# The bias as one row spread by a matmul, and the first calls of ScalarE and VectorE in another order

### Which function is being tuned?

```python
h = einsum('bsi,oi->bso', x, W) + b                     # x (8,128,512), W (512,512), b (512,)
h = h + einsum('bsi,bio->bso', x, 2 * mask - 1) * coeff[:, None, None]
y = (silu(h @ W_gate.T) * (h @ W_up.T)) @ W_down.T      # W_gate, W_up (1376,512)
return x + y
```

### What does the change do?

The bias is loaded as one row of 2 KB by GpSimd's queue; before, SyncE loaded it into all 128 partitions. GpSimd fills a row of 128 ones. TensorE multiplies the two (one float32 matmul with one row of contraction) into a PSUM bank, behind nine warming matmuls in place of twelve, and ScalarE copies the bank to the `bias` tile. VectorE's additions wait for that copy. SyncE issues the load of x1 behind those of w2 and w3. ScalarE casts x1 behind the four tiles of `w` and the copy of the bias; VectorE makes the residue of x1 behind the three of `w`, and scales the coefficients after that.

```diff
+        bias_row = at("bias_row", [1, D], o_u)
+        ones = at("ones", [1, P], o_u + 2048)
...
@@ SyncE
-            def load_bias():
-                sp.dma_start(bias[:, :], b_d.partition_broadcast(P)).then_inc(s_bias_in, 16)
             load_x(0)
-            load_x(1)
             load_w(2)
             load_w(3)
+            load_x(1)
             load_coeff()
             load_mask(0)
-            load_bias()
             load_x(2)
@@ GpSimd
+            def load_bias():
+                nc.gpsimd.dma_start(bias_row[:, :], b_d.unsqueeze(0)).then_inc(s_bias_in, 16)
+            def make_ones():
+                nc.gpsimd.memset(ones[:, :], 1.0).then_inc(s_ones, 1)
             clear_warm()
             clear_zeros()
+            load_bias()
+            make_ones()
             make_ident()
@@ ScalarE
+            def take_bias():
+                a.wait_ge(s_spread, 1)
+                nc.scalar.copy(bias[:, :], q[1][:, :]).then_inc(s_bias, 1)
             split_x(0)
-            split_x(1)
             split_w(0)
             split_w(1)
             split_w(2)
             split_w(3)
+            take_bias()
+            split_x(1)
@@ VectorE
             def add_bias(b):          # and evacuate_h(b)
-                v.wait_ge(s_bias_in, 16)
+                v.wait_ge(s_bias, 1)
             split_x(0)
-            split_x(1)
             split_w(0)
             split_w(1)
+            split_w(3)
+            split_x(1)
             scale_coeff()
-            split_w(3)
             make_sign(0, 0)
@@ TensorE
+            def spread_bias():
+                pe.wait_ge(s_ones, 1)
+                pe.wait_ge(s_bias_in, 16)
+                nc.tensor.matmul(q[1][:, :], ones[:, :], bias_row[:, :], start=True, stop=True).then_inc(s_spread, 1)
-            warm_up(12)
+            warm_up(9)
+            spread_bias()
             project_w(0)
```

More of the change, by code:

```diff
@@ L166, in build @@
         s_stored = sem("s_stored")
+        s_bias, s_ones, s_spread = sem("s_bias"), sem("s_ones"), sem("s_spread")
         s_zeros, s_zero, s_ident, s_warm = (sem(n) for n in ("s_zeros", "s_zero", "s_ident", "s_warm"))
```

### What does the profiler show before the change?

One profiled execution on the slowest core, in us unless ns is written; L12 is line 12 of the kernel. 1 busy time (PEld: TensorE's weight loads), 2 busy tenths in 40 slices (PEclk: granted clock), 3 DMA queues, 4 the chain that ended last, 5 costly groups with the idle time before them and its releaser, 6 DMA issues.

```text
span 204.6 us, 2518 instructions
## 1 busy us (share of the span) xinstructions
PE 198.9 (97%) x888; PEld 162.8 (80%) x888; DVE 158.7 (78%) x172; ACT 116.4 (57%) x154; POOL 64.4 (31%) x64
## 2 busy tenths in 40 slices
PE   7899999999999999999999999999999999999994
PEld 5488889888888888888878886888887888888882
DVE  0637799999997725858498699689899978979631
ACT  4570639998787767364756543558357376436000
POOL 2225330004002092845949899620600000000000
PEclk9999999999999999999999999999999999999999
DMA  6899978256341397303223002200000000011232
GB/s 203 304 406 404 404 279 303 84 187 205 103 154 51 116 388 267 104 0 118 91 103 95 9 10 95 106 0 0 2 0 0 3 0 0 0 54 51 103 128 77
DMA packets 8940, 25.59 MB, mean 125 GB/s; under 512 B 1120, under 2 KB 1376, under 8 KB 8800
## 3 DMA queue, kind: packets, MB, share of 16 engines
q1 hardware_dynamic: 8496, 24.78, 33.4%
q10 hardware_dynamic: 432, 0.66, 1.0%
HBM read 23.33 MB, written 2.10 MB: 124 GB/s over the span
## 4 chain that ended last, share of the span: by engine, by line
PE 88%; DVE 4%; DMA 3%; issue 1%; ACT 1%; SPq 1%; DVEq 0%; ACTq 0%
PE q L1134 72%; DMA w<-w_dram 3%; PE q L1149 2%; PE q L1162 2%; PE q L1163 2%; PE q L1143 2%; PE q L1146 2%; DVE w_lo L857 2%; PE q L1192 2%; DVE act L882 2%; PE q L1176 1%; PE q L1177 1%; PE q L1181 1%; SPq L202 0%; DVEq L25 0%
## 5 line engine op out<-in xcount | busy, mean ns | idle before, releaser
L1134 PE MATMUL q<-ft_hi,w_hi 128*128 128x512 f32 x110 | 34.0, 391 | 0.5 <-ACT q L512 0.5
L1134 PE MATMUL q<-ft_lo,w_hi 128*128 128x512 f32 x110 | 33.9, 389 | 0.0
L1134 PE MATMUL q<-ft_hi,w_lo 128*128 128x512 f32 x110 | 33.9, 389 | 0.0
L1134 PEld LDWEIGHTS q<-ft_hi,w_hi 128*128 128x128 f32 x110 | 20.5, 188 | 5.4 <-issue 0.9
L1134 PEld LDWEIGHTS q<-ft_hi,w_lo 128*128 128x128 f32 x110 | 20.6, 188 | 4.3
L857 DVE TENSOR_TENSOR w_lo<-s_raw,w_hi 128x1280 fp32r<-128x1280 f32 x11 | 19.9, 1809 | 5.4 <-ACT w_hi L521 5.4
L1134 PEld LDWEIGHTS q<-ft_lo,w_hi 128*128 128x128 f32 x110 | 20.6, 188 | 4.3
L338 POOL TENSOR_TENSOR s_raw<-s_raw 128x256 f32<-128x256 f32 x11 | 10.4, 946 | 33.7 <-DMA s_raw<-gate_up_dram 33.7
L521 ACT CAST w_hi<-s_raw 128x1280 fp32r<-128x1280 f32 x11 | 14.0, 1269 | 10.1 <-PE q L1134 8.6
L1134 PE MATMUL q<-af_lo,df_hi 128*128 128x512 f32 x70 | 19.5, 390 | 0.0
L1134 PE MATMUL q<-af_hi,df_hi 128*128 128x512 f32 x70 | 19.4, 389 | 0.0
(11 more groups left out here) (119 smaller groups left out, 405.4 us busy)
## 6 DMA issues: line engine op xcount, KB each, us to landing
mask<-mask_dram SPq DMA_DIRECT2D x16, 512.0 KB, 8.1
s_raw<-gate_up_dram SPq DMA_DIRECT2D x11, 512.0 KB, 3.2
g_raw<-gate_up_dram SPq DMA_DIRECT2D x11, 256.0 KB, 5.2
d_raw<-down_dram SPq DMA_DIRECT2D x1, 2816.0 KB, 10.8
xT<-xT_dram SPq DMA_DIRECT2D x8, 256.0 KB, 7.2
yT_dram<-y SPq DMA_DIRECT2D x7, 256.0 KB, 2.0
w<-w_dram ACTq DMA_DIRECT2D x2, 256.0 KB, 4.2
w<-w_dram SPq DMA_DIRECT2D x2, 256.0 KB, 5.9
```

The lines of the kernel that those rows point to most:

```text
L1134: return nc.tensor.matmul(out, stationary, moving, start=start, stop=True, skip_group_check=True)
```

### How long did it take before?

| | |
|---|---|
| median of 3 runs | 206.7 us (206.31 to 206.86) |
| the profiled execution | 206.37 us |
| its span | 204.6 us |
| TensorE busy | 198.9 us, 97% of the span |
| VectorE busy | 158.7 us, 78% |
| ScalarE busy | 116.4 us, 57% |
| GpSimd busy | 64.4 us, 31% |
| granted TensorE clock | 1.0 of full speed |

### What happened to the run time?

The edit cost 1.3% of the run time.

| | before | changed |
|---|---|---|
| median | 206.67 us (206.31 to 206.86, 4 runs) | 209.09 us (208.67 to 210.29, 4 runs) |
| the profiled execution, its span | 206.37, 204.6 us | 208.67, 206.9 us |
| mean granted TensorE clock in it | 1.000 | 0.992 |

The changed kernel is slower: ratio 1.0134, 95% interval 1.0111 to 1.0157, or 2.4 us. Its four runs were 208.67 and 208.68 us with a mean granted clock of 0.992 and 0.991, and 209.49 and 210.29 us with 1.0; the trace is of the first.

What follows compares the result with a forecast made beforehand. The prediction took the start to be bound by the wait for w's fourth load, its ScalarE cast, then TensorE alone. A gain of 0.85 less 0.15 is 0.7 us, 206.7 to 206.0 us, between 205.3 and 206.8.

Steps and rivals of the forecast that it cites:

- A microsecond at the start reaches the end, since TensorE is never idle for long behind it: Start of the kernel: TensorE waits for weight tiles, then is never idle long, so a microsecond won should reach the end.
- The warming matmuls and the spread fit ahead of 6.5 us if the row lands by 5 us: TensorE's start: warming matmuls and a float32 matmul, estimated 1 to 2 us, fit before 6.5 us given the 2 KB row.
- The strongest way to the other side: the row lands late, 207.2 us: Start: row takes 7 us, spread ends near 8.5, TensorE idles, `project_w(0)` ends near 11.1; chance of slower 0.10.
- With x1 behind the last two tiles of w, w's last cast ends at 7.85, its residue at 8.6, and 0.85 us remain: First projections: `project_w(0)` ends near 9.3, not 10.57; late x1 leaves some 0.85 of 1.3 us.
- Bias bytes gone, later loads follow; about 0.15 us lost at the second mask: Later loads: bias frees 256 KB, 0.64 us at 408 GB/s; just-in-time second mask halves lose about 0.15 us.

### Why was the prediction wrong?

**The main cause.** TensorE ran out of work at the start and its clock fell to half (from 2.4 to 1.2 GHz). In the changed kernel nine matmuls on zeros (the warming matmuls) run first, then the float32 matmul that makes the bias tile of the 2 KB row (the spread), then `project_w(0)`. TensorE idled from 5.55 to 7.31 us, waiting for the 2 KB row; then the clock was granted at half from about 8.8 us on, and `project_w(0)` took 4.55 us (8.40 to 12.95). With 17 warming matmuls in place of nine and the row as late as ever, `project_w(0)` took 2.94 us (8.73 to 11.67) at full clock and the kernel 207.35 us in place of 209.09: 1.7 of the 2.4 us lost come back. Between the two traced executions (208.67 and 207.31 us) it is 1.4 us; the median of the changed kernel also holds its two slower runs, which no trace explains. The other 0.7 is the late start of `project_w(0)` behind the row and the spread. The number of warming matmuls alone can lose nearly as much: in the kernel before with only the new orders (x1 loaded and split behind the tiles of `w`), so without the row and the spread, nine in place of twelve cost 1.2 us (207.75 against 206.52 us), with the clock at half from 8 to 11 us.

The Trainium skill, TensorE: Matmul & The Clock Gate, section "What's actually happening", says it in a sentence: "the default state is throttled, and activity releases the throttle." The traces agree as far as they go: the first nine warming matmuls took 4.20 us, while twelve took 4.77 in the kernel before; and in the pair of kernels that differ by three warming matmuls the clock fell behind 1.0 us of work from 5 to 8 us and stayed up behind 1.95 us. How much work is enough they do not settle, for in one execution with the row filled in place and not loaded the clock fell behind 2.14 us of work in the same stretch.

Point by point:

- *A microsecond at the start reaches the end, since TensorE is never idle for long behind it.* Right, in the other direction: the first matmul of `project_w(1)` came 2.38 us later, the profiled execution took 2.3 us more. It is not exact: in one execution without the row's load that matmul came 1.39 us later than before, and the time was 1.0 us longer.
- *The warming matmuls and the spread fit ahead of 6.5 us if the row lands by 5 us.* This is the step that failed. The row landed at 7.18 us, 5.9 us after its issue; the trace's first packets of GpSimd's queue moved only after 5 us. The spread ended at 8.40. And the step counted warming matmuls only as time taken from TensorE, not as what keeps its clock up. With nine it did not always stay up, even where nothing waited for the row: with the row filled in place and not loaded, six of ten runs were at 207.75 us or above, three of them with a mean clock of 0.992, and a traced one at 207.33 us ran at half clock from about 8.2 to 11.6 us.
- *The strongest way to the other side: the row lands late, 207.2 us.* The late row was foreseen here, the price was not. The row was to take 7 us to land, and took 5.9; the spread was to end near 8.5, and ended at 8.40; but `project_w(0)` was to end near 11.1, as at full clock, and ended at 12.95. With the clock held up the price of the late row was 0.7 us (207.35 us), near the 0.5 of this rival; the fall of the clock, which it did not have, came on top with 1.7 us in the medians. The chance given to slower was 0.10, though in the kernel before only 0.7 us lay between the end of the warming matmuls, 6.1 us, and the first real one, 6.8, and no row showed a small load landing by 5 us.
- *With x1 behind the last two tiles of w, w's last cast ends at 7.85, its residue at 8.6, and 0.85 us remain.* This failed too: nothing of the gain was measured. The new orders of loads and calls alone took 206.52 us, a ratio of 0.9998 (0.9989 to 1.0007). The last tile of `w` did land earlier, at about 7.7 in place of 8.15 us, though not at the 7.2 of the forecast. But the second tile, on ScalarE's queue, landed at 7.0 in place of 5.8; ScalarE casts in order, so the casts of the last three tiles ran one behind the other from 7.03 on, and the last ended at 8.69 in place of 8.81. The last residue then took 1.36 in place of 0.68 us and ended at 10.08, no earlier than the 10.02 of before. It ran beside GpSimd's residue (8.25 to 9.54); with the row issued by SyncE, where GpSimd's ended just as it began, the same subtraction took 0.69. The Trainium skill, SBUF — State Buffer, section "SBUF: two separate sides", states that a VectorE operation with two inputs in SBUF and a GpSimd operation that reads SBUF share a port pair by an exclusive lock, where the one that comes second blocks; the traces agree in that VectorE's subtraction doubled beside GpSimd's, and none of them shows the lock itself.
- *Bias bytes gone, later loads follow; about 0.15 us lost at the second mask.* Not seen: in the trace of the changed kernel TensorE did not wait for a mask, but it came over two microseconds later itself, so the term is not tested.

**What stays open.** Some runs of the changed kernel (209.49 and 210.29 us) and of the one without the row's load (209.0 to 209.1) were slower still, with a mean granted clock of 1.0. No trace caught one. A clock that rises late in them, with no fall on record, would fit, but that was only argued. A mean of 1.0 does not exclude it, for the column of the clock says 1.00 also while the warming matmuls come at 0.43 us from each other, the distance of half clock. Why the row took 5.9 us on GpSimd's queue was not taken apart either. Issued by SyncE it was there by 5.05 us in one trace, and yet that kernel's ten runs went from 206.22 to 209.56 us. And of the loads of `w` it stays open how they share the DMA engines; the traces show only when each tile landed. Nor is it separated how much of the fall in the changed kernel belongs to the wait for the row and how much to the three warming matmuls taken out: eight more of them filled the one and replaced the other, and the changed kernel with twelve was not run.

### What carries over to other kernels?

Warming matmuls are not filler that can be traded for the time they take: too few of them, or a wait put between them and the real work (here for a small load on another queue), can cost the clock for microseconds after it. Measure a few more before taking any out. Before moving a load, look at which tile would then be the last to arrive for the engine that takes them in order; freeing bytes ahead of one queue can make the other queue's tile late. A small load is not a fast one while the large loads of the start are under way: the 2 KB row took 5.9 us and the 4 KB of coefficients 6.6.

### What did the runs show of the hardware?

- The granted clock fell not during the idle time but after TensorE had resumed, at no fixed distance: at about 8.8 us in the changed kernel, where the idle time ended at 7.31; at about 9.6 in its second traced execution (7.09); and at once, at about 7.8, in the kernel with nine warming matmuls and no row (7.75). So the work that runs at half clock is the real one.
- One float32 matmul of a row of ones with a row of 512 came out as two matmul records and held TensorE for 1.05 to 1.09 us at full clock, where a matmul of fp32r operands of 128 x 512 takes 0.23.
- The recorded clock is no proof of full speed in the first microseconds: it reads 1.00 from 1 to 5 us in the changed kernel, where nine warming matmuls took 4.20 us, as at half clock; twelve took 4.77 in the kernel before, so the last three came at the distance of full clock.
- The same kernel can have several levels of time: 206.5 to 206.8, 207.8 to 207.9 and 209.0 to 209.1 us without the row's load, against 206.2 to 206.9 in all ten runs with twelve warming matmuls and no spread. Two of its executions have a trace: at 206.63 us the clock held, at 207.33 it was at half from about 8.2 to 11.6 us.
